# Plain fp32 operands for the routed gate and up products, a ring of 12 gathered rows, and four w_down low parts made earlier

### What does this kernel compute?

```python
def _L0_ffn_ref(hidden_states, router_w, w_gate, w_up, w_down, sh_gate, sh_up, sh_down, sh_gate_w):
    E, K = (16, 4)
    I_MOE, I_SH = (176, 704)
    h = hidden_states.reshape(-1, orig[-1])
    logits = h @ router_w.T
    probs = jax.nn.softmax(logits.astype(jnp.float32), axis=-1)
    top_vals, top_idx = jax.lax.top_k(probs, K)
    ...
    g = jnp.einsum('nh,ehi->eni', h, w_gate)
    u = jnp.einsum('nh,ehi->eni', h, w_up)
    y = jnp.einsum('eni,eih->enh', jax.nn.silu(g) * u, w_down)
    routed = jnp.einsum('enh,ne->nh', y, comb)
    shared = jax.nn.silu(h @ sh_gate) * (h @ sh_up) @ sh_down
    sg = jax.nn.sigmoid(h @ sh_gate_w)
    return (routed + sg * shared).reshape(orig)
x = x + _L0_ffn_ref(_L0_cond_ref(x, ...), ...)
```

### Which lines change?

The routed gate and up weights are no longer split: the high and low copies, their instructions and their semaphores go, and so do the parts of the gathered tile. The ring of rows grows from 4 to 12, gathers are issued further ahead, the first four low parts of w_down are made during the shared chunks, and y is cleared after the last gate and up products of the shared network instead of its last down products. Tiles in SBUF are laid out anew.

```diff
-    ROWS = 4
+    ROWS = 12
...
-    ACT_WITHIN = {(0, 0): (0, 1), (0, 1): (2, 3), (1, 0): (5,), (1, 1): (6,), (2, 0): (7,), (2, 1): (11,),
-                  (3, 0): (12,), (3, 1): (14,)}
-    POOL_LOWS, DVE_LOWS = 14, 2
+    LOW_EARLY = 4
+    gathers_by = [min(TILES, AHEAD + 4 + v + v // 4) for v in range(SEGS)]
...
-        routed_gu_lo = sb("routed_gu_lo", [P, E, KD, 2 * I], F32R)
+        routed_gu = sb("routed_gu", [P, E, KD, 2 * I])
...
-        hg_hi = sb("hg_hi", [P, 2, KD, P], F32R)
-        hg_lo = sb("hg_lo", [P, 2, KD, P], F32R)
+        hg = sb("hg", [P, 2, KD, P])
...
             sp.wait_ge(zeros_done, 1)
-            sp.wait_ge(down_done, NH * SHARED)
+            sp.wait_ge(up_ready, NH * SHARED)
...
-            chunk_gate_up(0)
-            chunk_down(0)
-            split_low((1,))
-            chunk_gate_up(1)
-            split_low((3,))
...
+            for f in range(SHARED):
+                chunk_gate_up(f)
+                chunk_down(f)
+                if f == 3:
+                    for e in range(LOW_EARLY):
+                        down_low(e)
...
-            for t in range(ROWS):
-                gather(t)
-            down_low(0)
-            gathered, finished = ROWS, 0
+            gathered, finished = 0, 0
             for v in range(SEGS):
                 if v == X_AT:
                     add_x()
-                while gathered < min(TILES, tiles_by[v] + ROWS):
+                while gathered < gathers_by[v]:
                     gather(gathered)
                     gathered += 1
-                if 0 < v < E:
-                    down_low(v)
+                if v + LOW_EARLY < E:
+                    down_low(v + LOW_EARLY)
...
-                if t == 0:
-                    act.wait_ge(up_ready, NH * SHARED)
...
-                nc.scalar.activation(hg_hi[:, v % 2, :, :].rearrange("p k s -> p (k s)"),
+                nc.scalar.activation(hg[:, v % 2, :, :].rearrange("p k s -> p (k s)"),
                                      hs[:, bass.ds(ring[v], 1), :, :].rearrange("p o k s -> p (o k s)"),
-                                     ACT.Copy).then_inc(hg_hi_done, 1)
+                                     ACT.Copy).then_inc(hg_done, 1)
...
-                split_high(ACT_BEHIND.get((f, 1), ()))
-                if SHARED - LOADS <= f < SF:
-                    high_down(f - (SHARED - LOADS))
+                if f == 2:
+                    high_down(0)
+                if f == 3:
+                    high_down(1)
+                    high_down(2)
+                if f == 4:
+                    high_down(3)
...
-                dve.wait_ge(hg_hi_done, v + 1)
-                nc.vector.tensor_tensor(hg_lo[:, v % 2, :, :].rearrange("p k s -> p (k s)"),
-                                        hs[:, bass.ds(ring[v], 1), :, :].rearrange("p o k s -> p (o k s)"),
-                                        f32(hg_hi[:, v % 2, :, :]).rearrange("p k s -> p (k s)"),
-                                        ALU.subtract).then_inc(hg_lo_done, 1)
...
-                    pe.wait_ge(routed_lo_dve, DVE_LOWS)
-                    pe.wait_ge(routed_lo_pool, POOL_LOWS)
+                    for q in range(LOADS):
+                        pe.wait_ge(routed_in[q], 16 * 2 * KD)
...
-                terms = [(h, w, k) for h, w in ((hg_hi, routed_gu_hi), (hg_hi, routed_gu_lo), (hg_lo, routed_gu_hi))
-                         for k in range(KD)]
-                for n, (h, w, k) in enumerate(terms):
-                    if n == 2 * KD:
-                        pe.wait_ge(hg_lo_done, v + 1)
-                    mm = nc.tensor.matmul(rgu_ps[b][:, 0:2 * I], h[:, b, k, :],
-                                          w[:, bass.ds(expert[v], 1), k, :].rearrange("p o c -> p (o c)"),
-                                          start=n == 0, stop=n == len(terms) - 1)
+                for k in range(KD):
+                    mm = nc.tensor.matmul(rgu_ps[b][:, 0:2 * I], hg[:, b, k, :],
+                                          routed_gu[:, bass.ds(expert[v], 1), k, :].rearrange("p o c -> p (o c)"),
+                                          start=k == 0, stop=k == KD - 1)
                 mm.then_inc(rgu_ready, 1)
```

More of the change, by code:

```diff
@@ L70, in adaln_moe_ffn @@
     tiles_by = [min(TILES, AHEAD + v) for v in range(SEGS)]
-    ACT_WITHIN = {(0, 0): (0, 1), (0, 1): (2, 3), (1, 0): (5,), (1, 1): (6,), (2, 0): (7,), (2, 1): (11,),
-                  (3, 0): (12,), (3, 1): (14,)}
-    ACT_BEHIND = {(0, 1): (4,), (2, 0): (8, 9, 10), (3, 0): (13,), (3, 1): (15,)}
-    DVE_WITHIN = {(0, 1): (2,)}
-    DVE_BEHIND = {(0, 0): (0,)}
-    POOL_LOWS, DVE_LOWS = 14, 2
     LG = 32
@@ L81, in adaln_moe_ffn @@
     EL = E // LOADS
-    LATE = 12
+    LOW_EARLY = 4
+    gathers_by = [min(TILES, AHEAD + 4 + v + v // 4) for v in range(SEGS)]
     assert NH == 2 and KD == 2 and NT == 8 and NA * RANK == P and 2 * SR == P and 0 < IA <= P == 1 << 7
-    assert E == POOL_LOWS + DVE_LOWS == 16 and N * TOP_K == TILES * P and TILES - RING <= REACH <= RING - AHEAD - 2
+    assert E == 16 and N * TOP_K == TILES * P and TILES - RING <= REACH <= RING - AHEAD - 2
     assert all(tiles_by[v] >= min(TILES, v + 2) for v in range(SEGS)) and tiles_by[SEGS - REACH] == TILES
-    assert NT * (D + 4 * E) <= (E - LATE) * KD * 2 * I
+    assert all(tiles_by[v] <= gathers_by[v] <= tiles_by[v] + ROWS for v in range(SEGS)) and gathers_by[-1] == TILES
     assert TOP_K * N <= 4096 and TOP_K * NT * D <= E * KD * 2 * I
@@ L122, in adaln_moe_ffn @@
         down_pair = sb("down_pair", [P, E, D], F32R)
-        with ExitStack() as raw:
-            routed_gu = sb("routed_gu", [P, E, KD, 2 * I], at=raw)
         with ExitStack() as last:
             pick_sb = sb("pick_sb", [P, TOP_K, NT, D], at=last)
-        routed_gu_lo = sb("routed_gu_lo", [P, E, KD, 2 * I], F32R)
+        routed_gu = sb("routed_gu", [P, E, KD, 2 * I])
         with ExitStack() as passing:
@@ L151, in adaln_moe_ffn @@
             logitsT = sb("logitsT", [LG, N], at=passing)
[L152 to L159, removed]
+        rows = sb("rows", [P, ROWS, D])
+        hs = sb("hs", [P, RING, KD, P])
+        h_row = sb("h_row", [P, NT, D])
+        shifted = sb("shifted", [P, NT, E])
+        expd = sb("expd", [P, NT, E])
+        probs = sb("probs", [P, NT, E])
+        picked = sb("picked", [P, NT, E])
         with ExitStack() as tokens:
@@ L165, in adaln_moe_ffn @@
             shared_gu_lo = sb("shared_gu_lo", [P, 2, KD, IS], F32R, at=tokens)
-        hs = sb("hs", [P, RING, KD, P])
+        y = sb("y", [P, RING, D])
         r_silu = sb("r_silu", [P, 2, I])
@@ L238, in adaln_moe_ffn @@
         inner = silu
-        rows = sb("rows", [P, ROWS, D])
-        hg_hi = sb("hg_hi", [P, 2, KD, P], F32R)
-        hg_lo = sb("hg_lo", [P, 2, KD, P], F32R)
+        hg = sb("hg", [P, 2, KD, P])
         down_signed = sb("down_signed", [P, 2, D], F32R)
-        y = sb("y", [P, RING, D])
         acc = [[ctx.enter_context(nc.psum_tensor(f"acc_{o}_{t}", [P, HALF], F32)) for t in range(NH)]
@@ L306, in adaln_moe_ffn @@
         count_copied = sem("count_copied")
-        routed_hi_done = sem("routed_hi_done")
-        routed_lo_pool = sem("routed_lo_pool")
-        routed_lo_dve = sem("routed_lo_dve")
         hot_done = sem("hot_done")
@@ L326, in adaln_moe_ffn @@
         hs_done = sem("hs_done")
-        hg_hi_done = sem("hg_hi_done")
-        hg_lo_done = sem("hg_lo_done")
+        hg_done = sem("hg_done")
         rgu_ready = sem("rgu_ready")
@@ L378, in shared_out @@
             return shared_ps[n // 2][:, n % 2 * D:(n % 2 + 1) * D]
-        def routed_parts(e):
-            return routed_gu_lo[:, e, :, :], routed_gu_hi[:, e, :, :], routed_gu[:, e, :, :]
         def tiles_at(v):
@@ L513, in chunk_down, with down_low @@
                 last.then_inc(wdn_lo_done, 1)
[L515 to L520, removed]
-            chunk_gate_up(0)
-            chunk_down(0)
-            split_low((1,))
-            chunk_gate_up(1)
-            split_low((3,))
[L528 to L542, removed]
+            def down_low(e):
+                pool.wait_ge(down_hi_done, e // EL + 1)
+                nc.gpsimd.tensor_tensor(down_lo[0:IA, e, :], down_w[0:IA, e, :], f32(down_hi[0:IA, e, :]),
+                                        ALU.subtract).then_inc(down_lo_done, 1)
+            for f in range(SHARED):
[4 more added lines that the diff above has]
+                        down_low(e)
             def gather(t):
@@ L561, in send @@
                                              y[:, t % RING, :], None).then_inc(sent[t % SENT], 16)
[L563 to L567, removed]
             def add_x():
@@ L675, in high_half @@
                                      ACT.Copy).then_inc(inner_hi_done, 1)
[L677 to L684, removed]
             def high_down(q):
@@ L702, in keep_tile @@
                 act.wait_ge(tr_ready, t + 1)
-                if t == 0:
-                    act.wait_ge(up_ready, NH * SHARED)
                 if t >= RING:
```

(47 more changed lines are left out.)

### Where does the old version spend its time?

One profiled execution on the slowest core, in us unless ns is written; L12 is line 12 of the kernel. 1 busy time (PEld: TensorE's weight loads), 2 busy tenths in 40 slices (PEclk: granted clock), 3 DMA queues, 4 the chain that ended last, 5 costly groups with the idle time before them and its releaser, 6 DMA issues.

```text
span 223.4 us, 4197 instructions
## 1 busy us (share of the span) xinstructions
PE 178.4 (80%) x1125; PEld 153.9 (69%) x1125; DVE 162.8 (73%) x429; ACT 115.6 (52%) x288; POOL 122.4 (55%) x134
## 2 busy tenths in 40 slices
PE   6799999899883996889999987898699999950000
PEld 6687689778663875768878876787599999940000
DVE  0474387878999966469999986555568888940994
ACT  2537998567354345876766744464355555410000
POOL 6003094949689228896878926777735555560000
PEclk9999999999999799999999999999999999995555
DMA  5999999994000003593124802344432211124982
GB/s 151 251 362 330 319 303 272 213 228 179 0 0 3 0 0 95 160 371 131 51 68 71 215 26 95 120 141 164 144 119 94 75 70 75 70 95 170 362 337 94
DMA packets 26303, 33.66 MB, mean 151 GB/s; under 512 B 4697, under 2 KB 21930, under 8 KB 26026
## 3 DMA queue, kind: packets, MB, share of 16 engines
q1 hardware_dynamic: 21586, 23.62, 34.9%
q0 software_dynamic: 3216, 9.44, 13.5%
q10 hardware_dynamic: 1480, 0.34, 0.8%
HBM read 22.91 MB, written 6.29 MB: 131 GB/s over the span
## 4 chain that ended last, share of the span: by engine, by line
POOL 25%; issue 21%; DVE 20%; PE 18%; DMA 10%; ACT 4%; DVEq 1%; ACTq 0%; POOLq 0%; SPq 0%
POOL picks L559 12%; POOL rows L550 8%; PE acc L1161 5%; DVE lane_hot L969 4%; POOL down_lo L566 4%; DVE x_sb L1141 4%; PE up_ps L1161 3%; DMA rows<-h_rows,slot_token 3%; DMA router_sb<-in_L_ffn_router_w_dram 3%; DMA pick_sb<-picks 3%; DVE up_ps L908 2%; DVE inner_lo L915 2%; PE gate_ps L1161 2%; PE gate_ps L1393 2%; ACT inner_hi L674 2%
## 5 line engine op out<-in xcount | busy, mean ns | idle before, releaser
L559 POOL DMA_INDIRECT picks<-y,slot_dest x32 | 31.7, 992 | 27.2 <-DVE y L1114 24.5
L550 POOL DMA_INDIRECT rows<-h_rows,slot_token x32 | 32.6, 1019 | 15.3 <-issue 9.2
L1041 DVE TENSOR_TENSOR hg_lo<-hs,hg_hi 128x256 fp32r<-128x256 f32 x47 | 23.7, 503 | 14.7 <-ACT hg_hi L728 14.5
L520 POOL TENSOR_TENSOR routed_gu_lo<-routed_gu,routed_gu_hi 128x704 fp32r<-128x704 f32 x14 | 25.1, 1799 | 11.2 <-ACT routed_gu_hi L684 11.2
L786 ACT ACTIVATE r_silu<-gate_ps 128x176 f32<-128x176 f32 x47 | 15.0, 318 | 24.6 <-PE gate_ps L1393 24.5
L1393 PE MATMUL gate_ps<-routed_gu_hi,hg_hi 128*128 x94 | 25.4, 351 | 1.3 <-ACT hg_hi L728 0.6
L1393 PE MATMUL gate_ps<-routed_gu_hi,hg_lo 128*128 x94 | 24.1, 337 | 0.3 <-DVE hg_lo L1041 0.2
L1114 DVE SCALAR_TENSOR_TENSOR y<-acc,weights,y 128x256 f32 x47 | 22.4, 476 | 2.6 <-PE acc L1431 1.6
L1393 PE MATMUL gate_ps<-routed_gu_lo,hg_hi 128*128 x94 | 22.9, 324 | 0.0
L707 ACT ACTIVATE hs<-up_ps 128x256 f32<-128x256 f32 x32 | 12.5, 389 | 18.1 <-PE up_ps L1363 18.1
L728 ACT ACTIVATE hg_hi<-hs 128x256 fp32r x47 | 19.4, 414 | 2.2 <-PE gate_ps L1393 0.6
(11 more groups left out here) (194 smaller groups left out, 500.2 us busy)
## 6 DMA issues: line engine op xcount, KB each, us to landing
pick_sb<-picks SPq DMA_DIRECT2D x8, 512.0 KB, 7.7
routed_gu<-in_L_ffn_w_gate_dram SPq DMA_DIRECT2D x8, 352.0 KB, 5.5
routed_gu<-in_L_ffn_w_up_dram SPq DMA_DIRECT2D x8, 352.0 KB, 6.9
down_short<-in_L_ffn_w_down_dram SPq DMA_DIRECT2D x2, 1024.0 KB, 17.4
y<-zeros SPq DMA_DIRECT2D x2, 1024.0 KB, 8.6
down_w<-in_L_ffn_w_down_dram SPq DMA_DIRECT2D x1, 1792.0 KB, 12.8
y<-zeros SPq DMA_DIRECT2D x12, 128.0 KB
x_sb<-in_x_dram SPq DMA_DIRECT2D x2, 512.0 KB, 6.2
```

Of the source, the lines that this page charges most:

```text
L520: nc.gpsimd.tensor_tensor(lo, raw, f32(hi), ALU.subtract).then_inc(routed_lo_pool, 1)
L550: nc.gpsimd.indirect_dma_start(rows[:, t % ROWS, :], None, h_rows, bass.IndirectOffsetOnAxis(ap=slot_token[:, t:t + 1], axis=0)).then_inc( ...
L559: nc.gpsimd.indirect_dma_start(picks, bass.IndirectOffsetOnAxis(ap=slot_dest[:, t:t + 1], axis=0), y[:, t % RING, :], None).then_inc(sent[ ...
L1041: nc.vector.tensor_tensor(hg_lo[:, v % 2, :, :].rearrange("p k s -> p (k s)"), hs[:, bass.ds(ring[v], 1), :, :].rearrange("p o k s -> p (o ...
```

### How long did it take before?

| what | us |
|---|---|
| median of 3 runs (225.42 to 230.3) | 226.26 |
| the profiled execution's own time | 225.16 |
| its span in the profile | 223.4 |
| first gather issued by GpSimd | 82.47 |
| first product of a segment on the chain of waits | 88.31 |
| last indirect DMA that sends a tile | 200.33 |

### Did it help?

The edit saved 3.6% of the run time.

| | before | after |
|---|---|---|
| median, us | 227.41 (225.42 to 230.3) | 218.22 (217.97 to 218.75) |
| ratio to before, 95% interval | | 0.9635 [0.9581, 0.969] |
| span of the profiled execution, us | 223.4 | 215.6 |

The change makes the kernel 3.7% faster. Executions over 1.5% longer than the shortest of their kernel are left out of every ratio, but not of the medians. The span's 7.8 us come from gains and losses, which this table shows by stages. Its times are read from the timelines: the first gather, the silu of a segment (one ScalarE instruction each, 47 in all), the last indirect DMA that sends a tile.

A forecast was written before the change was run, and what follows sets the result against it. GpSimd bounded the early routed stage, TensorE the last 16 segments; afterwards TensorE everywhere. Gains of 11.5 and some 3 us, less 3.7 and 1 us back, made about 10 us: 216 us, range 208 to 226.

The forecast's parts named there:

- the shared stage: Stage before the routed one: VectorE, busy 19.7 of 20 us beside a busy GpSimd, loses the splits; some 3 us less.
- the start of the routed stage: At the first gathers: clearing y earlier now falls onto them and gives 1 us back.
- The price of plain fp32: Gate and up of each routed segment: two plain fp32 products, estimated 1.2 us, replace six, adding 0.23 us of TensorE time.
- the last 16 segments: End of the routed stage, TensorE already the limit: each segment rises by 0.23 us, 3.7 us back.
- The rival: Routed gate and up: fp32 pair costs 2.6 us, segment 3.4 us or more, time 245 us or beyond 270; slower given 0.12.
- TensorE as the limit of the middle: First 31 routed segments: TensorE at 2.24 us each takes 69.5 us instead of about 81, 11.5 us less.
- the old limit: First part of the routed stage before the change: GpSimd's gather and low-part subtraction set the pace, 2.37 us a segment.

### Why the prediction held in the whole and missed in its parts

The forecast was 216 us, 10 us less than before; measured are 218.22 us, a ratio of 0.9635 [0.9581, 0.969]. The time lies in the range, but that is in part luck: the shared stage gave 5.3 us more than forecast, and against it the start of the routed stage lost 3.9 us more and the middle gave 3.2 us less.

- **The price of plain fp32: right.** Two products for six were to cost TensorE 0.23 us more a segment, reckoned from the two records that each early fp32 product left and from a transposition's 0.11 us. The pair takes 1.18 us against 0.97, and a late segment 2.00 us against 1.79; over the last 16 segments 3.5 us are given back, forecast 3.7. The Trainium skill, page "FP8 and Floating Point Precision", section "TensorE Precision Notes", says that true fp32 takes four passes through the array. By it, an estimate: 2 x 352 columns x 4 at 2.4 GHz are 1.17 us; the trace agrees with 1.18. The rival, 2.6 us for the pair as in the first microseconds, appeared only at half the clock, where the first pair took 2.71 us.
- **TensorE as the limit of the middle: right in rate, too large in size, half right in cause.** A segment with its rows' transpositions was to take 2.24 us and takes 2.22. But the first 31 segments were to take 11.5 us less. From the silu of the 2nd to that of the 31st the gain is 8.3 us; from the first product of gate and up to the 32nd segment's it is 5.0 us (79.8, which the forecast read as about 81, to 74.8 us), as the first two segments now take 9.6 us and not 6.0. The forecast put the old limit at GpSimd's gather and subtraction, 2.37 us a segment. But the way from the 2nd silu to the 16th gives only 1.6 us. The larger gain, 6.7 us, lies between the 16th and the 31st, where sends and gathers alternated on GpSimd, some 2.6 us a pair, and TensorE waited 6.4 us for rows in the middle of the kernel before. With the ring used as four slots alone the kernel took 224.35 us, ratio 0.994 [0.99, 0.9979], 6.9 us of the gain lost (0.0305 of 227.41), all behind the 16th segment.
- **The shared stage: the step that was most wrong.** With the splits gone "some 3 us less" was forecast, from a busy VectorE; the first gather came 8.3 us sooner. This is the main cause of the outcome, beside the middle's 8.3 us. VectorE's small operations on the routing numbers sat on the chain, and took 24.2 us of it where they take 17.2 us after the change. Several that began inside one of GpSimd's subtractions ended with it: 1.48 us for eight numbers, 0.17 us after the change. Others are not held: a reduction inside the same subtraction took 0.17 us (before, 43.90 us). With only the 14 GpSimd subtractions put back, the kernel took 228.35 us, ratio 1.0057 [1.0004, 1.0109]: the whole gain gone. With only the 16 ScalarE copies put back it took 220.18 us, and the first gather came 0.8 us later. The Trainium skill, page "SBUF — State Buffer", section "Who interferes with whom", says that VectorE and GpSimd share a pair of SBUF ports, that a VectorE instruction with two SBUF inputs, or one in a two-port mode, contends with GpSimd there, and that the one behind waits for the whole instruction. The trace agrees, both ways: the 1.43 us subtraction on single numbers from SBUF, held to the end of a GpSimd subtraction, and against it the product of a PSUM tile with one SBUF tile, which took 0.69 us while a GpSimd subtraction ran (before, 54.29 us).
- **The start of the routed stage: a term too small.** One microsecond was set down for the earlier clearing of y; the way from the first gather to the second segment grew by 4.9 us. TensorE stood idle three times for 1.54, 0.56 and 1.16 us, and its clock was granted at half from some 81 to 91 us. With 14 spare products in those places, and the clearing as early, the clock stayed full, the way shrank from 16.2 to 13.3 us, and the kernel took 214.07 us, ratio 0.9442 [0.9356, 0.9527]. The clearing has a part too: with it put back late the kernel took 215.22 us, ratio 0.9416 [0.9316, 0.9515]. Its traced execution gains 1.8 us, and the clock fell there all the same; the ratio says some 5 us, from two executions with a mean clock of 0.937 and 0.946, against 0.924 to 0.926 with the change. How much the clearing costs, and whether by the clock, stays open.

So the sum on the trace is -8.3 (shared stage) + 4.9 (start) - 8.3 (2nd to 31st segment) + 3.5 (the late ones) + 0.4 (to the last send) = -7.8 us. The four low parts made early play no part that was measured: without them the kernel took 217.39 us, ratio 0.9546 [0.9483, 0.961], which overlaps the interval of the change.

### What carries over to other kernels?

An operation on a few numbers that takes over a microsecond, and far less elsewhere, may be held: look on the timeline for the instruction of another engine that ends at the same moment, and price a removal by those holds and by what stands behind them, not by an engine's busy share. Where one queue does both the gathers and the sends, let the gathers run ahead before the sends begin. When a stage gets faster, look at what its engine then waits for at the border to the next: here filling idle times of 3.3 us in all kept the clock full and made the start 3 us shorter.

### What did the runs show of the hardware that I had not expected?

- After idle times of 1.54, 0.56 and 1.16 us with work between them the granted clock fell from 2.4 to 1.2 GHz, and it came back some 10 us later, TensorE busy all that while. Filled with spare products, the same stretch kept the full clock. The length of the idle times doesn't settle it: one of 1.92 us in the kernel before, and three of 1.29, 0.91 and 1.61 us with GpSimd's 14 subtractions put back, left the clock at 1.00.
- A plain fp32 product of 352 columns takes 0.59 us (1.18 / 2), a float32r product 0.16 (0.97 / 6): six float32r products of high and low parts cost TensorE 0.21 us less a segment than the two plain ones. The splitting that they need cost more: its 14 subtractions on GpSimd, put back alone, took the whole gain of the change (ratio 1.0057).
- A GpSimd subtraction of 128x704 (1.72 us) held a VectorE operation on one number for nearly its whole length (1.43 us), while a reduction beside another such subtraction took 0.17 us.
